# A bias product moved to TensorE in the first attention, and the order of the softmax attention's beginning

### Which function is being tuned?

```python
x = x + attn_a(layernorm(x))    # linear attention: (q k^T) v per head, no softmax; 8 heads
x = x + ffn(layernorm(x))       # 8 experts, top 2, hidden 352
x = x + attn_b(layernorm(x))    # softmax(q k^T / sqrt(8)) v; 16 heads of 8; biases on q, k, v, o
x = x + ffn(layernorm(x))
```

### What was edited?

In the first attention the query bias's product with `vk_wo` no longer goes to `p_fold` and through VectorE's `bias`; TensorE writes it, repeated for four tiles, into each result bank, and the result's matmuls add to it. VectorE adds only `bo`, which waits for no product. In the softmax stage queries and the first half of the keys are projected before the second half of the input is transposed; the value products move in between the scores; ScalarE copies all four heads of the second half of the keys; GpSimd's zeroing and its subtractions wait for later events, the latter for the first unit's maxima; three `whole` buffers replace two; and five places of a step, not six, make two scores.

```diff
--- before.py
+++ after.py
@@ -232,7 +232,7 @@
 
 
 
-    BY_VECTOR, BY_SCALAR = (0, 1), (2, 3)
+    BY_VECTOR, BY_SCALAR = ((0, 1), ()), ((2, 3), (0, 1, 2, 3))
 
     def __init__(self, nc, c, ctx):
         self.nc, self.c = nc, c
@@ -284,7 +284,6 @@
         vk = s.sb("vk", [P, P])
         vk_wo = s.sb("vk_wo", [P, D])
         fold = s.sb("fold", [P, D])
-        bias = s.sb("bias", [P, D])
         warm = s.sb("warm", [P, CHUNK])
         rooted = s.sb("rooted", [P, 1])
         p_t = [s.psum(f"p_t{u}", [P, CHUNK]) for u in range(2)]
@@ -305,7 +304,6 @@
         inverted = s.sem("inverted")
         product_ready = s.sem("product_ready")
         product_kept = s.sem("product_kept")
-        biased = s.sem("biased")
         y_ready = s.sem("y_ready")
         x_done = s.sem("x_done")
         next_inverted = s.sem("next_inverted")
@@ -416,13 +414,9 @@
             nc.vector.tensor_tensor(vk[:], p_fold[:, 0], mask, ALU.mult).then_inc(product_kept, 1)
             dve.wait_ge(product_ready, VKWO)
             nc.vector.tensor_copy(vk_wo[:], p_fold[:, 1]).then_inc(product_kept, 1)
-
-            dve.wait_ge(product_kept, FOLD_KEPT)
-            nc.vector.tensor_tensor(bias[:], p_fold[:, 3], bo, ALU.add).then_inc(biased, 1)
-            dve.wait_ge(biased, 1)
             for u, (lo, hi) in enumerate(HALVES):
                 own.did(nc.vector.tensor_tensor(c.x[:, lo:hi, :], c.x[:, lo:hi, :],
-                                                bias[:].unsqueeze(1).broadcast_to([P, CT, D]), ALU.add))
+                                                bo.unsqueeze(1).broadcast_to([P, CT, D]), ALU.add))
             for u, (lo, hi) in enumerate(HALVES):
                 dve.wait_ge(y_ready, u + 1)
                 own.wait(own.n)
@@ -438,6 +432,10 @@
         def _(pe):
             def gram_of(t):
                 return nc.tensor.matmul(p_gram[:, 0:D + 1], xn[:, t, 0:D], xn[:, t, :], start=t == 0, stop=t == TILES - 1)
+
+            def bias_of(u):
+                nc.tensor.matmul(p_y[u][:], bq, vk_wo[:].unsqueeze(1).broadcast_to([P, CT, D]), start=True, stop=False,
+                                 skip_group_check=True)
 
             def turn(t):
                 return nc.tensor.transpose(p_t[t // CT][:, t % CT * P:(t % CT + 1) * P], xn[:, t, 0:D], c.ident)
@@ -476,14 +474,16 @@
             nc.tensor.matmul(p_fold[:, 1], vk[:], wo, start=True, stop=True).then_inc(product_ready, 1)
             fill(nc, c, p_spare, 1)
             pe.wait_ge(product_kept, VKWO_KEPT)
-            nc.tensor.matmul(p_fold[:, 2], wq, vk_wo[:], start=True, stop=True)
-            nc.tensor.matmul(p_fold[:, 3], bq, vk_wo[:], start=True, stop=True).then_inc(product_ready, 1)
-            fill(nc, c, p_spare, 1)
+            nc.tensor.matmul(p_fold[:, 2], wq, vk_wo[:], start=True, stop=True).then_inc(product_ready, 1)
+            bias_of(0)
             pe.wait_ge(xnt_ready, 2)
             pe.wait_ge(product_kept, FOLD_KEPT)
             for u, (lo, hi) in enumerate(HALVES):
+                if u:
+                    bias_of(u)
                 for t in range(lo, hi):
-                    last = nc.tensor.matmul(p_y[u][:, t - lo, :], xnt[:, t * P:(t + 1) * P], fold[:], start=True, stop=True)
+                    last = nc.tensor.matmul(p_y[u][:, t - lo, :], xnt[:, t * P:(t + 1) * P], fold[:], start=False, stop=True,
+                                            skip_group_check=True)
                 last.then_inc(y_ready, 1)
             keep_warm(nc, p_t[0][:], xnt[:, 0:CHUNK], WARM_LAST)
             fill(nc, c, p_t[0], FILL_LAST)
@@ -987,7 +987,7 @@
     PAIRS = TILES // PAIR
     SLOTS = GH * PAIRS
     LEAD = 7
-    TWICE_AT = (1, 3, 5, 7, 9, 11)
+    TWICE_AT = (1, 3, 5, 7, 9)
     RING = 3
 
     O_COPY_AT, O_T_AT, O_AT = 2, 4, 5
@@ -1010,7 +1010,7 @@
         s = Stage(nc, c, ctx, tag)
         sem = s.sem
 
-        whole = [s.sb(f"whole{u}", [P, HALF]) for u in range(2)]
+        whole = [s.sb(f"whole{u}", [P, HALF]) for u in range(3)]
         xn = c.xn
         xnt = [s.sb(f"xnt{u}", [P, HALF]) for u in range(2)]
         q_st = [s.sb(f"q_st{g}", [P, OWN], F32R) for g in range(GROUPS)]
@@ -1096,7 +1096,8 @@
         PROJ = 2 * PARTS
         FREE = [bank[n] for n in (5, 6, 3)]
         STACK_AT = 2
-        EARLY_AT = (5, 6, 8)
+        EARLY_AT = (5, 7, 12)
+        VALUES_AT = (2, 3)
 
         def proj_bank(n):
             return (bank[5], bank[6], p_m)[n] if n < FIRST else FREE[n - FIRST]
@@ -1123,8 +1124,8 @@
         def alone(h, half):
 
             for heads, done in ((padded.BY_VECTOR, vector_alone), (padded.BY_SCALAR, scalar_alone)):
-                if h in heads:
-                    return done, half * len(heads) + heads.index(h) + 1
+                if h in heads[half]:
+                    return done, half * len(heads[0]) + heads[half].index(h) + 1
 
         def own_strip(h, half):
 
@@ -1185,12 +1186,14 @@
                 nc.gpsimd.memset(neg_max[u][:], 0.0).then_inc(neg_zeroed, 1)
 
             nc.gpsimd.memset(v_all[:, :, :, DB:DB + 1], 1.0).then_inc(ones_ready, 1)
+            pool.wait_ge(stack_ready, FIRST)
             for g in range(1, GROUPS):
                 nc.gpsimd.memset(q_st[g][:].bitcast(F32), 0.0).then_inc(neg_zeroed, 1)
+            pool.wait_ge(qm_ready, 1)
             for n in range(FIRST, len(PROJ)):
                 pool.wait_ge(whole_ready, n - FIRST + 1)
                 pool.wait_ge(low_ready, n + 1)
-                nc.gpsimd.tensor_tensor(all_of(n, 1), whole[n % 2][:], all_of(n, 0).bitcast(F32),
+                nc.gpsimd.tensor_tensor(all_of(n, 1), whole[n - FIRST][:], all_of(n, 0).bitcast(F32),
                                         ALU.subtract).then_inc(pool_stack_ready, 1)
                 if n == len(PROJ) - 1:
                     own = c.x[:, 0:OWN_TILES, :]
@@ -1208,7 +1211,7 @@
 
             def alone_of(half):
                 act.wait_ge(stack_ready, 2 + half)
-                for h in padded.BY_SCALAR:
+                for h in padded.BY_SCALAR[half]:
                     dst, src = own_strip(h, half)
                     nc.scalar.activation(dst, src, ACT.Copy).then_inc(scalar_alone, 1)
 
@@ -1225,10 +1228,7 @@
                 by_row = c.pack_b["bqk_all"][:, keys:keys + 1]
                 act.wait_ge(proj_ready, n + 1)
                 nc.scalar.activation(all_of(n, 0), proj_bank(n)[:], ACT.Identity, bias=by_row).then_inc(low_ready, 1)
-                if n >= FIRST + 2:
-
-                    act.wait_ge(pool_stack_ready, n - FIRST - 1)
-                nc.scalar.activation(whole[n % 2][:], proj_bank(n)[:], ACT.Identity, bias=by_row).then_inc(whole_ready, 1)
+                nc.scalar.activation(whole[n - FIRST][:], proj_bank(n)[:], ACT.Identity, bias=by_row).then_inc(whole_ready, 1)
 
             def copy_v(u):
                 act.wait_ge(v_ready, u + 1)
@@ -1255,15 +1255,15 @@
                 act.wait_ge(nat_t_ready, n + 1)
                 nc.scalar.activation(o_nat_t[n][:], src[:, 0:UQ], ACT.Copy).then_inc(nat_t_copied, 1)
 
+            copy_xt(0)
+            for n in range(2):
+                low_of(n)
+            copy_xt(1)
+            alone_of(0)
+            low_of(2)
+            alone_of(1)
             for u in range(2):
-                copy_xt(u)
-            for n in range(FIRST):
-                low_of(n)
-                if n == 1:
-                    alone_of(0)
-            copy_v(0)
-            alone_of(1)
-            copy_v(1)
+                copy_v(u)
 
             nc.scalar.activation(exp_warm[:], c.ident[:, 0:1], ACT.Exp)
             for n in range(FIRST, len(PROJ)):
@@ -1290,7 +1290,7 @@
 
             def alone_of(half):
                 dve.wait_ge(stack_ready, 2 + half)
-                for h in padded.BY_VECTOR:
+                for h in padded.BY_VECTOR[half]:
                     nc.vector.tensor_copy(*own_strip(h, half)).then_inc(vector_alone, 1)
 
             def tile_max(n):
@@ -1375,7 +1374,6 @@
         def _(pe):
             def transposes(u):
                 if u:
-                    fill(nc, c, bank[0], 1)
                     pe.wait_ge(xn_ready, 1)
                 for t in range(CT):
                     last = nc.tensor.transpose(bank[3 + u][:, t * P:(t + 1) * P], xn[:, u * CT + t, :], c.ident)
@@ -1485,15 +1483,17 @@
                                             start=True, stop=True)
                 last.then_inc(y_ready, 1)
 
-            for u in range(2):
-                transposes(u)
+            transposes(0)
             fill(nc, c, bank[0], 1)
-            for n in range(FIRST):
+            for n in range(2):
                 project(n)
-            for u in range(2):
-                values(u)
+            transposes(1)
+            fill(nc, c, bank[0], 1)
+            project(2)
             for n in range(LEAD):
                 scores(n)
+                if n in VALUES_AT:
+                    values(VALUES_AT.index(n))
                 if n in EARLY_AT:
```

### What did one profiled run look like?

The page is one execution under the profiler, slowest core; times in us unless marked ns, Lnnn a source line. Parts: engine busy times, 40 slices in busy tenths (PEclk is TensorE's granted clock), DMA queues, the critical chain, the costliest instruction groups (busy, mean ns, idle before and its releaser), DMA issues. The chain is left out here.

```text
span 302.0 us, 6070 instructions; the slowest of 8 cores (298.9 to 302.0 us)
## 1 busy us (share of the span) xinstructions
PE 283.5 (94%) x2010; PEld 220.5 (73%) x2010; DVE 208.9 (69%) x586; ACT 177.0 (59%) x361; POOL 50.8 (17%) x70
## 2 busy tenths in 40 slices
PE   8999998999999998789999999999999989799994
PEld 4768777999999875446667667667666577689993
DVE  5598965576767565999988988888840466346762
ACT  6469936665555354736566766757768340555651
POOL 0400174443220003060000000000000003544100
PEclk9999999999999999999999999999999999999999
DMA  6993011110000000184101000100000010110001
GB/s 171 303 328 119 0 43 37 34 30 20 26 20 1 2 0 0 21 254 145 48 0 54 0 2 0 55 0 3 0 2 2 1 35 20 41 30 27 20 0 37
DMA packets 5773, 14.59 MB, mean 48 GB/s; under 512 B 1328, under 2 KB 1968, under 8 KB 5488
## 3 DMA queue, kind: packets, MB, share of 16 engines
q1 hardware_dynamic: 4528, 11.72, 12.4%
q0 software_dynamic: 1216, 2.49, 2.9%
HBM read 10.67 MB, written 3.41 MB: 47 GB/s over the span
## 5 line engine op out<-in xcount | busy, mean ns | idle before, releaser
L1244 ACT ACTIVATE s_prob<-s_bank 128x512 f32<-128x512 f32 x128 | 68.2, 605 | 35.2 <-PE s_bank L1446 34.6
L1299 DVE TENSOR_REDUCE s_row_max<-s_bank 128x1 f32<-128x512 f32 x128 | 80.0, 683 | 10.8 <-PE s_bank L1419 10.7
L1446 PEld LDWEIGHTS s_bank<-s_q_st,k_pad 128*128 128x128 f32 x256 | 42.9, 189 | 16.4 <-ACT s_prob L1244 7.8
L1419 PE MATMUL s_bank<-k_pad,s_q_st 128*128 128x512 f32 x128 | 52.2, 417 | 2.5 <-DVE s_row_max L1299 1.5
L1446 PE MATMUL s_bank<-s_q_st,k_pad 128*128 128x256 f32 x256 | 54.0, 300 | 0.3 <-ACT s_prob L1244 0.2
L654 POOL DMA_INDIRECT f_x_slot<-x_rows,f_x_index x38 | 37.9, 998 | 72.5 <-ACT hid L691 36.3
L919 PE MATMUL f_bank<-w_high,f_x_parts 128*128 x152 | 38.7, 337 | 0.7 <-DVE f_x_parts L835 0.7
L1459 PE MATMUL s_bank<-s_prob,v_all 128*32 128x256 f32 x512 | 34.3, 385 | 0.4 <-ACT s_prob L1244 0.4
L948 PE MATMUL f_bank<-w_out,f_turned 128*128 x228 | 32.3, 278 | 1.1 <-DVE both L841 1.0
L691 ACT ACTIVATE hid<-f_bank 128x352 f32<-128x352 f32 x38 | 17.5, 462 | 25.4 <-PE f_bank L919 25.4
L696 ACT ACTIVATE f_turned<-f_bank 128x512 f32<-128x512 f32 (+2 forms) x44 | 23.7, 538 | 14.7 <-PE f_bank L935 12.2
(11 more groups left out here) (186 smaller groups left out, 374.6 us busy)
## 6 DMA issues: line engine op xcount, KB each, us to landing
w_in<-in_w_in SPq DMA_DIRECT2D x2, 1408.0 KB, 13.4
w_out<-in_w_out SPq DMA_DIRECT2D x2, 768.0 KB, 17.6
k_pad<-k_rows SPq DMA_DIRECT2D x12, 96.0 KB
k_rows<-s_k_high SPq DMA_DIRECT2D x4, 256.0 KB, 3.7
f_x_slot<-x_rows,f_x_index POOLq DMA_INDIRECT x38
s_q_st<-q_rows SPq DMA_DIRECT2D x12, 48.0 KB
pack_b<-in_pack_b SPq DMA_DIRECT2D x1, 516.0 KB, 18.6
x<-in_x SPq DMA_DIRECT2D x2, 256.0 KB, 3.6
```

The costliest lines, as they stand in the source:

```text
L1244: nc.scalar.activation(prob[n % (2 * GH)][:].rearrange("p a q -> p (a q)"), e_bank(n)[:], ACT.Exp, scale=SCALE).then_inc(exp_done, 1)
L1299: nc.vector.reduce_max(row_max[u % 2][:, t, h, half:half + 1], p_s[n % RING][:], AX_X).then_inc(max_done, 1)
L1419: nc.tensor.matmul(p_s[n % RING][:], q_st[g][:, at + t * P:at + (t + 1) * P], k_pad[g % 2][h][:, half * HALF:(half + 1) * HALF], start=Tru ...
L1446: last = nc.tensor.matmul(e_bank(n)[:, a * UQ:(a + 1) * UQ], k_pad[g % 2][h][:, first:first + P], q_st[g][:, at:at + UQ], start=True, stop ...
```

### How long did it take before?

| | us |
|---|---|
| median of 3 runs (lowest to highest) | 305.42 (304.71 to 305.52) |
| profiled execution, its own time | 303.95 |
| its span on the slowest core | 302.0 |
| TensorE busy (share of the span) | 283.5 (94%) |
| VectorE busy | 208.9 (69%) |
| ScalarE busy | 177.0 (59%) |
| GpSimd busy | 50.8 (17%) |

### What did the forecast say?

TensorE was taken to bound the kernel at both places. The sum 305.4 + 0.7 (first attention) - 1.3 (earlier first maxima) + 4.3 (wait at group 1) gave 309.1 us; the prediction was 309.0 us, range 305.0 to 311.3.

### What happened to the run time?

The kernel now needs 1.0% more time.

The change makes the kernel slower: 308.66 us (median of 4 runs, 307.69 to 309.37) against 305.06 us for the kernel before (304.24 to 305.52), ratio 1.0102, 95% interval 1.0065 to 1.0139. By the medians that is 3.6 us more, by the ratio about 3.1 us.

A forecast was written before the change was run, and what follows sets the result against it.

The forecast's parts named there:

- First attention, 0.7 us more: End of the first attention: a second bias product between the result halves lengthens TensorE's list; stage ends 0.7 us later.
- The first maxima only 1.3 us sooner, as the value products stand between the scores: Softmax beginning: first scores about 1.7 us forward, but 1.95 us of value products leave the maxima about 1.3 us sooner.
- GpSimd's late subtractions hold up group 1 by 4.3 us: Softmax, first score of group 1: subtractions wait for the maxima, queries land about 14.8 us after them, TensorE stands 4.3 us.
- No more than that wait behind it: Softmax, behind group 1's first score: the sum counts TensorE's 4.3 us wait there and no further loss after it.
- Five doubled places instead of six bring nothing: Softmax steps: five places making two scores instead of six move scores without removing any, so no time changes.
- The way to a faster kernel that was held against it: Stores land early, TensorE stands under 1 us, maxima 2.5 us sooner, first attention free: 303.9 us; faster by over 0.3%: 0.19.

### Why the forecast of a slower kernel came true, and where its steps missed

The main cause: GpSimd now begins its three subtractions only when the first unit's maxima are in the queries. The low parts of keys and queries are stored after that, and only then is all of group 1 (the second set of four heads) fetched. Counted from the softmax stage's start, the subtractions begin 3.2 us later than before (18.4 us instead of 15.2) and the keys' fetch 2.2 to 2.8 us later (cores 0, 3 and 7), while TensorE, which works in order, comes to the first score of group 1 about 3 us sooner. It stands there for 3.94 us on the slowest core (3.55 us or more on all eight). That wait of GpSimd alone (with the third buffer that lets ScalarE go on), put into the kernel before, took it from 304.70 to 309.97 us (ratio 1.0161, 1.0104 to 1.0217); with everything else of the softmax's change in and that wait out, and the first attention as before, the kernel took 305.36 us (ratio 1.0001, 0.9974 to 1.0028); and with the wait in and TensorE's need put off to the next step, TensorE stood 0.26 to 1.16 us and the time was 305.62 and 305.00 us in two runs, against 304.83 to 306.82 us before on the same chip. The whole change has 308.66 us against 305.06 us.

The prediction gave 309.0 us as the sum of a longer first attention (0.7), an earlier beginning (-1.3) and a wait at group 1 (4.3). That its sum is so close to the measured time is partly luck, because two misses offset each other.

- **First attention, 0.7 us more.** Right: 9.67 us before, 10.30 us after from the masked product to the next stage, the same on three cores of each. Each product of 512 columns takes about 0.9 us in two passes, and the second one lies between the halves of the results on the engine that ends last. VectorE's earlier additions bring nothing, as it wasn't last.
- **The first maxima only 1.3 us sooner, as the value products stand between the scores.** Missed: the term was 3.2 us (21.12 to 17.92 us from the stage's start). The first row maximum did come 1.7 us sooner (7.82 to 6.12 us after the start), as forecast. But the sixteen maxima of the unit then also took 1.2 us less, 10.64 us from the first one's start to the last one's end against 11.80 us (the slowest core of each trace). By the traces VectorE sets their pace, busy for 7.90 of the 8 us from 126 to 134 us before (core 5); its copies of two heads' keys (0.86 us) went to ScalarE, and the value products found room on TensorE. No run tests these parts alone. The last 0.3 us lie behind the maxima, where one operation on them took 0.52 us in the kernel before, with GpSimd at work, and 0.17 us now (core 7).
- **GpSimd's late subtractions hold up group 1 by 4.3 us.** Right in mechanism and near in size: the fetch began 9.4 us after the maxima were added (9.5 forecast), the data were there after 14.6 us (14.8 forecast), and from the maxima to the first score of group 1 it was 3.9 to 4.1 us longer. The stores already out of the way brought the fetch only a little forward: it began 5.2 to 5.5 us behind the last subtraction on the eight cores, where it was 5.7 to 6.8 us before. Fetch and need both follow the maxima, so that these came earlier than forecast left the wait at its size.
- **No more than that wait behind it.** Missed: the sum had no term for the clock. After the wait the granted clock is 0.50 and a pair of matmuls takes 0.63 us instead of 0.40. With TensorE kept busy by fillers during the wait, the clock stayed at 1.00 and the work from the first score of group 1 to the last but one pair of transposed scores in its step took 3.06 us instead of 4.36 us (core 0) and 5.48 us (core 7): 1.3 to 2.4 us. By times, these fillers alone brought the ratio to the kernel before from 1.0102 down to 1.0021 (0.9986 to 1.0056).
- **Five doubled places instead of six bring nothing.** Near, as far as the traces go: one score moves from step 1 to step 2, the stretch in step 1 behind the first score of group 1 is 0.3 us shorter (3.37 to 3.06 us at full clock), the rest of the stage 0.45 us longer (94.05 to 94.50 us), 0.1 us in all. No run has this edit alone.

With the sizes measured: 0.6 - 3.2 + 4.0 + 1.3 to 2.4 + 0.1 = 2.8 to 3.9 us, against 3.6 us by the medians and 3.1 us by the ratio. The way to a faster kernel that was held against it, that TensorE would stand under 1 us because two stores were already gone, did not happen: it stood 3.94 us.

### What carries over to other kernels?

When an engine off the critical path is made to start later, follow its product to the first place that asks for it, through every store and fetch, and compare that moment with the need, which the same change may have brought forward: here the need came about 3 us sooner and the fetch began 2.2 to 2.8 us later. A wait of TensorE as long as this one, with nothing to fill it, cost twice, once as the wait and once as the slow matmuls behind it. And a wait that looks idle may keep two engines apart, so taking it out gives back one cost and brings in another: with GpSimd's wait out of the change, three operations on the maxima took 3.4 us instead of 0.5 us beside GpSimd's work, and TensorE stood 3.3 us for them. Moving the need instead brought the time back to about that of before, with the wait still in.

### What did the hardware show that wasn't expected?

GpSimd's work stopped VectorE's smallest operations. When the wait was taken out of the change, three operations of 128 x 8 took 1.00, 1.19 and 1.18 us beside it, and 0.17 us each without. The last two ended with an instruction of GpSimd, at 133.95 and 135.17 us, where its last subtraction ended at 133.93 us and its addition of a bias to x at 135.14 us (core 0). The row maxima out of the result banks were not slowed (5.47 us for nine, 0.61 us each, while the subtractions ran in the changed kernel). The Trainium skill (SBUF — State Buffer, "SBUF: two separate sides") tells of a port pair that VectorE and GpSimd share and that one of them holds for a whole instruction; the trace agrees, as the slowed operations end with GpSimd's instructions to within 0.03 us. In the kernel before, the same addition met only the first of the three (core 7), which ended 0.02 us behind it:

```profile
132.13 1.26 POOL L1198 TENSOR_TENSOR x<-x,s_bias 128x512 f32<-128x512 f32 x1
...
132.89 0.52 DVE L1305 TENSOR_TENSOR s_unit_max<-s_row_max 128x8 f32<-128x8 f32 x1
```

The normalisation at the softmax stage's start fits too: its four operations took 1.76 us in the kernel before, beside GpSimd's zeroing of the queries' tiles, and 1.11 us after, with that zeroing moved behind them. In the kernel before with GpSimd's wait alone, where the zeroing stands as it was, they took 1.76 us again on seven cores and 2.41 us on the eighth.

The other surprise is how much the half clock can matter beside the wait that brings it: 1.3 to 2.4 us after 3.75 and 3.94 us of standing (cores 0 and 7). Not every wait brought it. With the need put off to the next step TensorE stood 1.16 us (core 3) and the granted clock stayed at 1.00; with GpSimd's wait out of the change it stood 3.3 us for the maxima and the clock fell to 0.50 behind that.
